# The last token block's norm set behind the first score products in an attention and expert kernel

**Profiler page.** One profiled execution on the slowest core, in us unless ns is written; L12 is line 12 of the kernel. 1 busy time (PEld: TensorE's weight loads), 2 busy tenths in 40 slices (PEclk: granted clock), 3 DMA queues, 4 the chain that ended last, 5 costly groups with the idle time before them and its releaser, 6 DMA issues.

```text
span 794.6 us, 16852 instructions
## 1 busy us (share of the span) xinstructions
PE 766.6 (96%) x5960; PEld 749.8 (94%) x5960; DVE 509.1 (64%) x1279; ACT 293.5 (37%) x567; POOL 255.5 (32%) x228
## 2 busy tenths in 40 slices
PE   6878999999999999998999999999999999999998
PEld 6768999999999989988999999999999999999997
DVE  5886777777777762599655555555555655555554
ACT  6562222222222226763433333333333343334332
POOL 5560210220224037633433333333333333333332
PEclk9897999999999999999999999999999999999999
DMA  7300000000003000002233232222333233322222
GB/s 269 129 27 1 28 2 27 26 0 27 0 0 107 2 6 36 1 1 75 66 108 103 61 104 100 100 99 62 100 104 104 66 106 103 100 81 80 61 62 101
DMA packets 25908, 52.37 MB, mean 66 GB/s; under 512 B 3344, under 2 KB 20624, under 8 KB 25872
## 3 DMA queue, kind: packets, MB, share of 16 engines
q1 hardware_dynamic: 25872, 51.90, 20.2%
HBM read 50.08 MB, written 1.81 MB: 65 GB/s over the span
## 4 chain that ended last, share of the span: by engine, by line
PE 86%; DVE 9%; ACT 2%; POOL 1%; issue 1%; DMA 1%; SPq 0%; DVEq 0%; ACTq 0%
PE bank L426 25%; PE bank L427 24%; PE bank L428 24%; PE bank L525 4%; PE bank L553 3%; PE bank L530 3%; PE bank L512 2%; DVE moving_parts L770 1%; DMA gated_heads<-in_w_tok 1%; DVE gated_heads L880 1%; DVE router L991 1%; PE bank L459 1%; POOL xn_lo L1415 1%; PE bank L467 1%; DVE router L1003 0%
## 5 line engine op out<-in xcount | busy, mean ns | idle before, releaser
L1506 POOL TENSOR_TENSOR gated_heads<-gated_heads 128x392 f32<-128x392 f32 x128 | 132.0, 1032 | 274.5 <-ACT gated_heads L1327 272.4
L1088 DVE TENSOR_TENSOR gated_heads<-bank,gated_heads 128x392 f32<-128x392 f32 x136 | 76.7, 567 | 165.1 <-POOL gated_heads L1506 144.5
L426 PE MATMUL bank<-xn_hi,weights_even 128*128 128x392 f32 x416 | 146.2, 351 | 6.2 <-DVE gated_heads L1088 2.6
L427 PE MATMUL bank<-xn_hi,weights_even 128*128 128x392 f32 x416 | 142.3, 342 | 0.0
L428 PE MATMUL bank<-xn_lo,weights_even 128*128 128x392 f32 x416 | 141.4, 340 | 0.0
L426 PE MATMUL bank<-xn_hi,weights_odd 128*128 128x392 f32 x384 | 134.3, 350 | 0.7 <-DVE gated_heads L1088 0.7
L427 PE MATMUL bank<-xn_hi,weights_odd 128*128 128x392 f32 x384 | 130.9, 341 | 0.0
L428 PE MATMUL bank<-xn_lo,weights_odd 128*128 128x392 f32 x384 | 130.2, 339 | 0.0
L1327 ACT ACTIVATE gated_heads<-bank 128x392 f32<-128x392 f32 x136 | 67.4, 499 | 165.9 <-PE bank L428 165.9
L1332 ACT ACTIVATE moving_parts<-gated_heads 128x392 fp32r<-128x392 f32 x136 | 71.6, 529 | 98.9 <-DVE gated_heads L1088 98.9
L426 PEld LDWEIGHTS bank<-xn_hi,weights_even 128*128 128x128 f32 x416 | 78.5, 189 | 7.9 <-DVE gated_heads L1088 2.9
(11 more groups left out here) (152 smaller groups left out, 1389.1 us busy)
## 6 DMA issues: line engine op xcount, KB each, us to landing
gated_heads<-comb_dram SPq DMA_DIRECT2D x128, 196.0 KB, 3.3
weights_raw<-in_w_ffn SPq DMA_DIRECT2D x17, 768.0 KB, 5.7
weights_raw<-in_w_qkvg SPq DMA_DIRECT2D x8, 512.0 KB, 3.6
gated_heads<-in_patches SPq DMA_DIRECT2D x4, 588.0 KB, 6.1
gated_heads<-in_patches SPq DMA_DIRECT2D x4, 392.0 KB, 4.2
out_ch<-token_store SPq DMA_DIRECT2D x4, 392.0 KB, 2.4
weights_raw<-in_w_o SPq DMA_DIRECT2D x2, 512.0 KB, 5.8
gated_heads<-in_patches SPq DMA_DIRECT2D x4, 196.0 KB, 3.0
```

The costliest lines, as they stand in the source:

```text
L426: pe.matmul(dst, wl, xh, start=first, stop=False)
L427: pe.matmul(dst, wh, xh, start=False, stop=False)
L1088: dve.tensor_tensor(hidden[e], bank[2 * e + 1][:, 0:BT], silu_g[e] if shared else weighted[e], ALU.mult).then_inc(s_hidden_done, 1)
L1506: pool.tensor_tensor(weighted[e], silu_g[e], comb[b % 2][:, e * BT:(e + 1) * BT], ALU.mult).then_inc(s_weighted_done, 1)
```

**Timings so far.**

| what | value |
|---|---|
| time, median of 3 runs | 794.78 us |
| the profiled execution's own time | 796.76 us |
| its span in the profile | 794.6 us |
| mean granted TensorE clock | 0.989 of full speed |
| TensorE busy | 766.6 us (96%) |
| VectorE busy | 509.1 us (64%) |
| ScalarE busy | 293.5 us (37%) |
| GpSimd busy | 255.5 us (32%) |
| TensorE's share of the chain of waits | 86% |
| loop of attention turns begins at | 72.67 us |

**Reference program.**

```python
h = patches @ W.T + b                       # 1568 tokens, 768 -> 256
n = layernorm(h)                            # eps 1e-5, without weights
xn = layernorm(n) * gamma + beta            # the norm within attention
Q, K, V, G = (xn @ w.T + c for w, c in ...) # 256 -> 1024 each, 16 heads of 64
# causal linear attention with a decay alpha for each head and state row:
#   S = alpha * S + k v^T ;  o = q S
a = n + (o * silu(G)) @ WO.T + bO
h = h + a                                   # so the residual is h + n
h = h + experts(layernorm(h))               # 2 shared and 32 routed experts, 8 chosen
```

**Patch.** The last block's token rows go to banks 4 and 5, ScalarE copies them to the residual's place in SBUF (`keep_h`), and statistics, norm and residual of that block read the copy, the residual in place. On TensorE the first score comes before that block's `turn_z`, and the key projection of block 1 moves ahead of it. Score banks are no longer cleared, and the counts that the clearing gave to the mask semaphore go. For the earlier blocks, `turn_z` of the block before now precedes the rest of the patch products, and `turn_h` follows them.

```diff
-            return 6 if b == BLOCKS - 1 else 2
+            return 4 if b == BLOCKS - 1 else 2          # norm_bank
...
             def turn_h(b):
                 pe.wait_ge(s_h_copied, 2 * (b + 1))
-                if 1 <= b < BLOCKS - 1:
+                if b == BLOCKS - 1:
+                    pe.wait_ge(s_xn_read, 2 * (BLOCKS - 1))
+                elif b >= 1:
                     pe.wait_ge(s_res_done, b)
...
                 patch_project(b + 1, range(early))
-                turn_h(b)
                 if b >= 1:
                     turn_z(b - 1)
-                patch_project(b + 1, range(early, KP))
+                    patch_project(b + 1, range(early, KP))
+                    turn_h(b)
+                else:
+                    turn_h(b)
+                    patch_project(b + 1, range(early, KP))
...
-                pe.wait_ge(s_masked, 2 * it + 2)
+                pe.wait_ge(s_masked, 2 * it)            # score; mix_values likewise
...
-            project(0, 0, 0, 0, first=True, mats=(0,))
-            turn_h(BLOCKS - 1)
-            project(0, 0, 0, 0, first=True, mats=(1,))
+            project(0, 0, 0, 0, first=True, mats=(0, 1))
             turn_z(BLOCKS - 2)
+            project(0, 1, 1, 0, mats=(0,))
             pe.wait_ge(s_res_done, BLOCKS - 1)
             project(0, 0, 0, 0, first=True, mats=(2, 3))
-            pe.wait_ge(s_xn_read, 2 * (BLOCKS - 1))
+            turn_h(BLOCKS - 1)
+            pe.wait_ge(s_zeroed, 1)
+            score(0, 0, mixed=False)
+            pe.wait_ge(s_h_kept, 2)
             turn_values(0, first=True)
+            project(0, 1, 1, 0, mats=(1, 2, 3))
+            project(0, 2, 2, 0, mats=(0,))
             pe.wait_ge(s_v_ready, 1)
             turn_z(BLOCKS - 1)
             pe.wait_ge(s_xn_read, 2 * BLOCKS)
-            pe.wait_ge(s_zeroed, 1)
-            project(0, 1, 1, 0, mats=(0,))
-            score(0, 0, mixed=False)
-            project(0, 1, 1, 0, mats=(1, 2, 3))
-            project(0, 2, 2, 0, mats=(0,))
...
+            def h_rows(b, g):                           # VectorE
+                if b == BLOCKS - 1:
+                    return res(b)[:, g * D:(g + 1) * D]
+                return two_banks(norm_bank(b), g)
+            def statistics(b):                          # first half of the old loop body
+                if b == BLOCKS - 1:
+                    dve.wait_ge(s_h_kept, 2)
+                else:
+                    dve.wait_ge(s_h_turned, b + 1)
...
+            def normalize(b):                           # second half, from the reciprocal on
...
-            for b in range(BLOCKS):
+            for b in range(BLOCKS - 1):
...
+                statistics(b)
+                normalize(b)
...
             scale_keys(0, 0, 0)
             scale_queries(0, 0)
             scale_keys(0, 1, 1)
-            dve.wait_ge(s_res_done, BLOCKS)
-            dve.memset(bank[6][:, 0:BT], 0.0).then_inc(s_masked, 1)
-            dve.memset(bank[7][:, 0:BT], 0.0).then_inc(s_masked, 1)
+            statistics(BLOCKS - 1)
             mask_scores(0)
+            normalize(BLOCKS - 1)
             scale_queries(0, 1)
...
+            def keep_h(b):                              # ScalarE
+                act.wait_ge(s_h_turned, b + 1)
+                for k in range(2):
+                    act.activation(res(b)[:, k * 2 * D:(k + 1) * 2 * D], bank[norm_bank(b) + k][0:GT, :],
+                                   ACT.Copy).then_inc(s_h_kept, 1)
...
-            root(BLOCKS - 1)
             affine(BLOCKS - 2)
             values(0, 0, 0)
+            keep_h(BLOCKS - 1)
             turned_values(0)
+            root(BLOCKS - 1)
+            gates(0, 0)
+            affine(BLOCKS - 1)
             residual(BLOCKS - 1)
-            affine(BLOCKS - 1)
-            gates(0, 0)
```

More of the change, by code:

```diff
@@ L242, in build @@
         s_h_turned = sem("h_turned")
+        s_h_kept = sem("h_kept")
         s_z_done = sem("z_done")
@@ L549, in mix_values @@
                 pe.wait_ge(s_og_done, it + 1)
-                pe.wait_ge(s_masked, 2 * it + 4)
+                pe.wait_ge(s_masked, 2 * it + 2)
                 for g in range(GROUPS):
@@ L651, in turn_x3 @@
                 if b == 0:
-                    pe.wait_ge(s_masked, STEPS * CH + 2)
+                    pe.wait_ge(s_masked, STEPS * CH)
                 else:
@@ L849, in fetch_biases @@
                                   1.0, None, ALU.mult).then_inc(s_bias_ready, 1)
-            fetch_biases(0, 0)
-            for b in range(BLOCKS):
-                if b + 2 < BLOCKS:
-                    split_patches(b + 2, range(0, 4, 2))
-                dve.wait_ge(s_h_turned, b + 1)
+            def h_rows(b, g):
[7 more added lines that the diff above has]
+                    dve.wait_ge(s_h_turned, b + 1)
                 for g in range(GROUPS):
-                    ins = dve.bn_stats(stat[:, g, :], two_banks(norm_bank(b), g))
+                    ins = dve.bn_stats(stat[:, g, :], h_rows(b, g))
                 ins.then_inc(s_stats, 1)
@@ L879, in _ @@
                 for g in range(GROUPS):
-                    ins = dve.tensor_scalar(z_tok[0:GT, g * D:(g + 1) * D], two_banks(norm_bank(b), g),
+                    ins = dve.tensor_scalar(z_tok[0:GT, g * D:(g + 1) * D], h_rows(b, g),
                                             mv[:, g, 0:1], zscale[:, g:g + 1], ALU.subtract, ALU.mult)
@@ L888, in _ @@
                                          op0=ALU.mult, op1=ALU.mult).then_inc(s_res_scale, 1)
+            fetch_biases(0, 0)
+            for b in range(BLOCKS - 1):
+                if b + 2 < BLOCKS:
+                    split_patches(b + 2, range(0, 4, 2))
+                statistics(b)
+                normalize(b)
                 if b + 2 < BLOCKS:
                     split_patches(b + 2, range(4, KP, 2))
-                for j in ((0,), (1, 2), (), ())[b]:
+                for j in ((0,), (1, 2), ())[b]:
                     tables(j)
@@ L1068, in norm @@
                 ins.then_inc(s_x3_done, 1)
+            dve.wait_ge(s_res_done, BLOCKS)
             norm(0)
@@ L1178, in residual @@
                 for g in range(GROUPS):
-                    ins = act.activation(res(b)[:, g * D:(g + 1) * D],
-                                         bank[norm_bank(b) + g // 2][0:GT, (g % 2) * D:(g % 2 + 1) * D],
+                    rows = res(b)[:, g * D:(g + 1) * D]
+                    src = bank[norm_bank(b) + g // 2][0:GT, (g % 2) * D:(g % 2 + 1) * D]
+                    ins = act.activation(rows, rows if b == BLOCKS - 1 else src,
                                          ACT.Identity, bias=res_bias[:, g:g + 1], scale=res_scale[:, g:g + 1])
```

**Outcome.** About level: a run takes 0.35% less time than it did.

| | before | after |
|---|---|---|
| time, median of 7 runs each | 796.02 us | 793.53 us |
| ratio, 95% interval | | 0.9965 [0.9953, 0.9978] |
| the profiled execution's own time | 796.76 us | 792.40 us |
| its span | 794.6 us | 790.6 us |
| mean granted TensorE clock | 0.989 | 0.993 |

The change makes the kernel faster by 0.35%, about 2.8 us (0.0035 x 796; the medians differ by 2.5). The forecast was 789.0 us, range 786.0 to 792.5: the direction is right, the gain is less than half of what was forecast. In these seven runs the kernel before took 796.02 us, 1.2 more than the 794.78 that the forecast started from, so gains are compared here and not times.

The account below looks back on a forecast made before the run. Ahead of the attention loop no engine's work bounds the time; TensorE waits for the last block's norm. Gains of 7.6 us, about 1 and about 1 given back, some 0.5 saved: net about 6, so 789.0 us, range 786.0 to 792.5.

Parts of the forecast that it names:

- Both idle stretches go, 5.0 us.: Ahead of the attention loop: TensorE's idle before the second key projection (2.35 us) and before the score (2.67) goes, 5.0 us.
- If TensorE stays busy enough to keep its clock, another 1.65 us for the score and 0.9 for the key projection.: Ahead of the loop: at full clock, first score and second key projection get shorter by about 1.65 and 0.9 us.
- its own closing argument for a slower kernel: Clock halves in new gaps near 46 to 51 us until the loop, doubling some 9 us of products: 796.5 us; slower 0.05.
- About 1 us is given back to the gates behind the table load, and about 1 at the loop's entry.: First gates wait behind last root and 1.28 us table load; at loop's entry last norm turn and second query scaling end last.
- Turning z ahead of h in the patch stage saves 0.5.: In the patch stage, TensorE turning z ahead of h saves some 0.5 us.
- The copies of the last block's rows hide behind the score.: Ahead of the loop: ScalarE's copies, about 1.2 us, hide behind the first score.
- In the loop nothing changes.: In the attention loop: no change in time; nearly all of the gain lies at the loop's start.
- Net about 6 us.: Whole kernel: gains less what is given back leave about 6 us, nearly all at the loop's start; faster 0.87.

**Why the prediction was wrong in size.**

The cause of the measured outcome is that the change moved the half-clock stretch ahead of the attention loop to other work instead of removing it. The kernel gained 2.8 us of about 6 forecast (ratio 0.9965 [0.9953, 0.9978]). In the kernel before, TensorE idled 2.35 us ahead of the second key projection and 2.67 us ahead of the first score, and both ran at half the granted clock. In the changed kernel it idles 3.49 us earlier on, before the turning of block 2's normalised rows, and the three projections behind that run at half clock: 18 products in 6.02 us. With 18 additional products, whose results nobody reads, put into that idle stretch and the block's norm left as late as it was, the 18 products of the projections took 3.28 us (51.28 to 54.56) and the first score came 2.81 us earlier. With 8 more such products in the idle stretch just ahead of the loop, so that the clock stayed full throughout, the kernel was 5.9 us faster than the one before (ratio 0.9926 [0.9910, 0.9943]). The Trainium skill, "TensorE: Matmul & The Clock Gate", Part 1, says that a monitor sets the clock to half or full by how busy the engine has lately been; the trace agrees, with 1.23 us of work in the stretch from 44 to 48 us, then a clock of 0.72 and 0.50 in the next two stretches of 4 us.

Point by point:

- *Both idle stretches go, 5.0 us.* They went: the first score starts 5.9 us earlier than before, counted from the first statistics of the patch stage (35.16 against 41.04). About 1.5 us of that is work that now stands behind the score, the turning of the values (0.64) and of the last block's z (0.84). And TensorE idles 3.49 us in a new place.
- *If TensorE stays busy enough to keep its clock, another 1.65 us for the score and 0.9 for the key projection.* This is the step that failed. The score did get its full clock, 1.84 us against some 3.3, and the key projection's term was, if anything, low: its six products took 2.33 us before (59.60 to 61.93), and a third of the 3.28 measured for 18 at full clock is 1.1, so 1.2 was to be had. But the half clock now took 2.8 us from the projections ahead of it. The forecast entered the condition as if it were met, though its own closing argument for a slower kernel named the gap near 46 to 51 us where it failed. That argument put the worst case at 796.5 us, 7.5 above the forecast, though doubling 9 us of products would add 9; the clock came back at the score, and the cost was 2.8 us.
- *About 1 us is given back to the gates behind the table load, and about 1 at the loop's entry.* Measured: 0.99 us of waiting for the gates, behind a table load of 1.28, and 1.73 us at the loop's entry.
- *Turning z ahead of h in the patch stage saves 0.5.* In the profiles 0.75 us: with the old order put back, the loop's second score, the one of turn 2, came that much later. The times don't confirm it: the median was 793.00 us with the old order and 793.53 with the new. What the forecast didn't see is that in the profiles the old order also has a gap of 3.12 us and then a half clock (0.50 from 32 to 36 us) in the patch stage, and the new one has neither. Little came of it, because block 2's norm was late in the changed kernel: its z was turned at 26.48 us from the first statistics, against 26.53 before. With the addition described below not held up it was 24.99.
- *The copies of the last block's rows hide behind the score.* Not quite: the copies lie on the chain of waits to the last statistics, 57.60 to 58.69, and the statistics follow at 58.72; but TensorE has the score and projections to do meanwhile.
- *In the loop nothing changes.* So it is, through the loop and on to a gap of TensorE near the start of the experts' stage: from the loop's second score to the work behind that gap it is 290.7 us in both profiles. From the second score to the end it is 715.4 us against 714.8. Behind that gap, 2.58 us long, the clock fell in the changed kernel (0.50 from 368 to 370 us), and in the kernel before, behind 2.56 us, it stayed at 1.00. With both idle stretches ahead of the loop filled it stayed at 1.00 too, behind 2.57 us, and the rest took 714.7. So the 0.6 us lies behind that gap, and a kernel with the change can be without it.
- *Net about 6 us.* With the clock held the gain was 5.9, but that the sum comes so close is partly luck: a held-up addition, described next, cost another 1.1 us that no term stands for. With that gone as well and the clock held, the kernel was 7.0 us faster than the one before (0.0088 x 797.23; ratio 0.9912 [0.9894, 0.9931]).

Why the idle stretch is so long was missed as well. VectorE's addition of epsilon to the variances of block 2's four groups of rows takes 0.17 us by itself; in the changed kernel it takes 2.11, because it starts 0.29 us after a GpSimd subtraction of 2.38 us over the second weight chunk, and it ends with it. In the kernel before, the same addition started at 45.66, just ahead of that subtraction at 45.83, and wasn't held. The chain of waits of the kernel before had the sign already, in another small operation of 1.73 us behind a norm, taken by the forecast as it stood.

Timeline of the kernel before: the addition that slipped through, and another small operation that did not.

```profile
45.66 0.17 DVE L871 TENSOR_SCALAR small<-small 98x4 f32<-98x4 f32 x1
...
45.83 2.40 POOL L1395 TENSOR_TENSOR weights_odd<-weights_raw,weights_odd 128x1024 fp32r<-128x1024 f32 x1
...
54.52 1.85 POOL L1415 TENSOR_TENSOR xn_lo<-gated_heads,xn_hi 128x784 fp32r<-128x784 f32 x1 [4.46 <-ACT xn_hi L1194]
...
54.57 1.82 DVE L887 SCALAR_TENSOR_TENSOR small<-small 98x4 f32<-98x4 f32 x1
```

With GpSimd's weight split moved behind the next two attention inputs, the addition took 0.17 us and block 2's rows could be turned 1.5 us earlier; TensorE still idled 2.05 us ahead of them. That alone made the time 791.82 us (ratio 0.9938 [0.9917, 0.9960]). In the profile the clock fell even so, but came back sooner. With the additional products in both kernels and the clock held, the held-up addition cost 1.1 us at the loop's second score by the profiles; the medians, 790.91 and 790.09 us, differ by 0.8, with overlapping intervals.

**What to carry to other kernels.**

When work is moved forward into a waiting time, ask what the engine now waits for and for how long: a TensorE gap that is moved can take its half clock with it to the products that follow, which may be more than before. Here that was 18 projection products in 6.02 us instead of 3.28. So a term "runs at full clock again" belongs in a sum only with a look at every gap that the new order leaves. Look also for small VectorE operations on SBUF that take two microseconds where others of their kind take 0.17: what matters there is whether GpSimd has started first, and a shift of some tenths of a microsecond decides it.

**What the runs showed of the hardware.**

- A VectorE operation over four SBUF columns waited for a whole GpSimd operation: 2.11 us (ending at 46.18, GpSimd's at 46.16) and 2.38 us with the patch stage's old order, against 0.17 us when it came first. The Trainium skill, "SBUF — State Buffer", section "SBUF: two separate sides", has the ports that the two engines share as "an **exclusive lock**, not a bandwidth split"; the traces agree. Operations that read PSUM weren't held: the four norm products of 0.54 us each ran as fast beside a GpSimd subtraction (46.11 to 47.95 us).
- Gaps of the same length didn't have the same effect on the clock. TensorE idled 1.73 us ahead of the loop in the changed kernel, in the one with the weight split later (1.73) and in the one with the 18 additional products alone (1.74); the clock stayed full in the first profile and fell to half in the two others, where it took 1.5 us from the first turn. Behind the gap of 2.56 to 2.58 us in the experts' stage the clock fell to 0.50 in four of the seven profiles and stayed at 1.00 in three. It differs between executions of one kernel, too: with the 18 additional products alone, three of six had a mean granted clock of 0.999 or 1.000 (789.24 to 790.27 us) and three 0.996 or 0.997 (791.96 to 792.43).
- Products in idle time that nobody reads paid: 26 of them, 5.0 us of TensorE's idle time (3.36 for 18 and 1.67 for 8), made the changed kernel faster by 0.0039 of the time before, by the ratios (0.9965 and 0.9926).
